# Sampling with whole-array products, and the mean subtracted in the copies instead of in the patches

## What was changed

- `offsets` multiplies with 128 columns of weights instead of 36, so tanh and `select` work on 128 rows instead of 36 (the rows beyond 36 meet zeros in `select_sample`), and `sums` takes 32 rows of each quarter instead of 27 (the mask is zero in the last five).
- The mean is no longer subtracted from the patches. Rows of the mean are written by 32 small transfers into the patches of taps outside the image and samples beyond the last; the copies compute `(sum - mean) / std` (DVE) or `sum / std - mean / std` (ACT). The mask loses its dependence on the set and shot.
- POOL does nothing in `sample`: DVE makes all three spreads of a set. ACT copies banks 0, 2 and 3, DVE bank 1.
- The rows of the mean are made in `prepare` before the convolutions, not after the first; the bias table is loaded by ACT's queue instead of SP's.

```diff
@@ -44,6 +44,7 @@
 STORE = PER * SET
 FULL = NS // STORE
 LEFT_OVER = NS - FULL * STORE
+OFFSETS = (SETS - 1) * SET + C
 STORES = FULL + 1
 
 TERMS = ((0, 0), (0, 1), (0, 2), (1, 0), (1, 1), (2, 0))
@@ -150,7 +151,7 @@
         bias_scaled = sems("bias_scaled")
         diag_ok, conv_mm, conv_out = sems("diag_ok"), sems("conv_mm"), sems("conv_out")
         features_zeroed = sems("features_zeroed")
-        rows_mm, rows_out, feat_ready = sems("rows_mm"), sems("rows_out"), sems("feat_ready")
+        rows_mm, feat_ready = sems("rows_mm"), sems("feat_ready")
         FIRST = 4
         PARAMS = 5
 
@@ -177,7 +178,7 @@
                 for dst, src in ((gmat, d["group_mean"]), (ident, d["identity"])):
                     sp.dma_start(dst[:], src).then_inc(consts_in, DMA)
                 front.load(sp, d)
-                sp.dma_start(kept.bias[:], d["bias_table"]).then_inc(kept.bias_in, DMA)
+                front.load_means(sp)
                 sp.wait_ge(third_part, BY_DVE)
                 sp.wait_ge(third_by_dve, WH - BY_DVE)
                 sp.dma_start(d["qw_parts"].rearrange("p c t -> c p t"), parts[:]).then_inc(front.q_stored, DMA)
@@ -249,7 +250,10 @@
                 dve.wait_ge(consts_in, 2 * DMA)
                 step(dve.tensor_scalar(diag[:], ident[:], group[:, 0:1], None, ALU.mult))
                 assert count[0] == TO_DIAG
-
+                dve.tensor_copy(front.mean[:], group[:, 0:1])
+                dve.tensor_scalar(front.minus[:], group[:, 0:1], front.rstd[:, 0:1], -1.0, ALU.mult, ALU.mult)
+                dve.wait_ge(rows_mm, 1)
+                dve.tensor_copy(front.mean_rows[:], gps[:, 512 - C:]).then_inc(front.mean_ok, 1)
 
                 dve.wait_ge(zeroed, 3)
 
@@ -273,8 +277,6 @@
                 dve.tensor_copy(c2[:, 1:, 1:], conv_ps(RS // 2, RS // 2)).then_inc(conv_out, 1)
                 for i in range(BY_DVE, WH):
                     third(dve, i, third_by_dve)
-                dve.wait_ge(rows_mm, 1)
-                dve.tensor_copy(front.mean_rows[:], qps[:, 0, 0:C]).then_inc(rows_out, 1)
 
             @block.scalar
             def _(act):
@@ -282,6 +284,7 @@
                 for dst, src in ((wq[:], d["wq_t"]), (small[:, 0:1], d["bq"]), (small[:, 1:2], d["gamma"]),
                                  (small[:, 2:3], d["beta"]), (taps[:], d["conv_taps"])):
                     act.dma_start(dst, src).then_inc(params_in, DMA)
+                act.dma_start(kept.bias[:], d["bias_table"]).then_inc(kept.bias_in, DMA)
                 act.wait_ge(dve_done, TO_VAR)
                 act.activation(std[:], var[:], ACT.Sqrt).then_inc(gn_sqrt, 1)
                 act.wait_ge(zeroed, 3)
@@ -333,12 +336,11 @@
                     last.then_inc(conv_mm, 1)
 
                 pe.wait_ge(dve_done, TO_DIAG)
+                pe.wait_ge(ones_set, 1)
+                pe.matmul(gps[:, 512 - C:], ones[:], diag[:], start=True, stop=True).then_inc(rows_mm, 1)
                 pe.wait_ge(q_padded, WH)
+                pe.wait_ge(front.mean_ok, 1)
                 convolve(0, qpad, PE_ROWS, RS - PE_ROWS, RS)
-                pe.wait_ge(ones_set, 1)
-
-                pe.wait_ge(q_kept, 1)
-                pe.matmul(qps[:, 0, 0:C], ones[:], diag[:], start=True, stop=True).then_inc(rows_mm, 1)
                 pe.wait_ge(conv_out, 1)
                 convolve(1, c1, 0, RS // 2, RS // 2)
                 pe.wait_ge(conv_out, 2)
@@ -355,12 +357,15 @@
         m = Memory(nc, stack)
         self.by_group = m.sb("features_by_group", [C, GROUPS, NW])
         self.mean_rows = m.sb("mean_rows", [C, C])
+        self.mean_ok = sems("mean_rows_ok")
+        self.mean = m.sb("gn_mean", [C, 1])
         self.rstd = m.sb("gn_rstd", [C, 1])
-        self.mask = m.sb("own_sample", [C, SETS, SHOTS, SC])
+        self.minus = m.sb("gn_minus_mean_by_std", [C, 1])
+        self.mask = m.sb("own_sample", [C, SC])
         self.tap_offsets = m.sb("tap_offsets", [C, 2])
         self.patch = m.sb("patch", [C, SETS, SHOTS, C])
-        self.offw = m.sb("off_w_t", [C, 2, SETS * SET])
-        self.select = m.sb("select_sample", [SET, SHOTS, C])
+        self.offw = m.sb("off_w_t", [C, 2, OFFSETS])
+        self.select = m.sb("select_sample", [C, SHOTS, C])
 
         self.q_parts = m.sb("q_window_parts", [C, 3, PIX], BF16)
         self.q_stored = sems("qw_stored")
@@ -380,6 +385,32 @@
         for i in range(self.PIECES):
             sp.dma_start(self.patch[:, self.piece(i)], d["patches"][:, self.piece(i)]).then_inc(self.patch_in[i], DMA)
 
+    def beyond(self):
+
+        yield from ((0, slice(32 * r, 32 * r + 3 * SC), slice(0, SHOTS)) for r in range(RS // (SHOTS * SC)))
+        for s in [RS - 1, *range(0, NS, RS)]:
+            q, i = divmod(s, SET)
+            r, k, j = i // (SHOTS * SC), i // SC % SHOTS, i % SC
+            step = SC if s == RS - 1 else 3 * SC
+            first = 32 * r + j + (step if s == 0 else 0)
+            yield q, slice(first, 32 * r + j + 2 * step + 1, step), slice(k, k + 1)
+
+    def patch_count(self, i):
+
+        return DMA * (1 + sum(self.piece_of(q) == i for q, _, _ in self.beyond()))
+
+    def load_means(self, sp):
+
+        sp.wait_ge(self.mean_ok, 1)
+        waited = set()
+        for q, rows, shots in self.beyond():
+            i = self.piece_of(q)
+            if i not in waited:
+                sp.wait_ge(self.patch_in[i], DMA)
+                waited.add(i)
+            n, count = len(range(*rows.indices(C))), shots.stop - shots.start
+            sp.dma_start(self.patch[rows, q, shots], self.mean_rows[0:n].unsqueeze(1).to_broadcast([n, count, C])).then_inc(self.patch_in[i], DMA)
+
 
 def sample(nc, d, kept, front, sems):
 
@@ -392,30 +423,22 @@
         m = Memory(nc, stack)
         QW = GROUPS * NW
         RING, CONSTS = 3, 4
-        POOL_FROM = 4
+        BY_ACT = (0, 2, 3)
         HALVES = 2
         coef = m.sb("coef", [C, RING, SHOTS, GROUPS, NW])
         shift = m.sb("shift", [C, 2, 2, SHOTS * QW])
         spread = m.sb("spread", [C, RING, SHOTS, GROUPS, NW, SC])
         out_sb = m.sb("samples_sb", [C, 2, NW, STORE])
-        tanhs = m.sb("offset_tanh", [SET, 2, 2 * QW])
-        ops = [m.ps(f"off_ps{u}", [SET, 512]) for u in range(2)]
+        tanhs = m.sb("offset_tanh", [C, 2, 2 * QW])
+        ops = [m.ps(f"off_ps{u}", [C, 512]) for u in range(2)]
         wide = m.ps("off_of_taps_ps", [C, 4, 256])
         sps = [m.ps(f"samples_ps{r}", [C, 512]) for r in range(TILES)]
 
         off_mm, tanh_done, select_mm, abs_done = sems("off_mm"), sems("tanh_done"), sems("select_mm"), sems("abs_done")
         hat_done, coef_ok = sems("hat_done"), sems("coef_ok")
-        patch_ok = sems("patch_ok")
-        spread_dve, spread_pool = sems("spread_dve"), sems("spread_pool")
+        spread_dve = sems("spread_dve")
         half_mm, act_out, dve_out = sems("half_mm"), sems("samples_out_act"), sems("samples_out_dve")
         stored = [sems(f"samples_stored{u}") for u in range(2)]
-
-        def by_pool(q):
-            return max(q + 1 - POOL_FROM, 0)
-
-        def by_dve(q):
-
-            return SHOTS * (q + 1) - by_pool(q)
 
         def spread_shot(eng, q, k, done):
             if q >= RING:
@@ -424,7 +447,7 @@
             eng.wait_ge(coef_ok, q + 1)
             shape = [C, QW, SC]
             weights = coef[:, q % RING, k].rearrange("p g w -> p (g w)").unsqueeze(2).to_broadcast(shape)
-            mask = front.mask[:, q, k].unsqueeze(1).to_broadcast(shape)
+            mask = front.mask[:].unsqueeze(1).to_broadcast(shape)
             eng.tensor_tensor(spread[:, q % RING, k].rearrange("p g w s -> p (g w) s"), weights, mask, ALU.mult).then_inc(done, 1)
 
         def move_out(eng, copy, q, r, done):
@@ -442,8 +465,8 @@
             def _(sp):
                 for u in range(STORES):
                     sets = min(PER * (u + 1), SETS)
-                    sp.wait_ge(act_out, 2 * sets)
-                    sp.wait_ge(dve_out, 2 * sets)
+                    sp.wait_ge(act_out, len(BY_ACT) * sets)
+                    sp.wait_ge(dve_out, sets)
                     if u < FULL:
                         sp.dma_start(d["samples"][u], out_sb[:, u % 2]).then_inc(stored[u % 2], DMA)
                     else:
@@ -452,29 +475,13 @@
                     sp.wait_ge(stored[u], DMA * STORES // 2)
                 sp.wait_ge(front.q_stored, DMA)
 
-            @block.gpsimd
-            def _(pool):
-
-                def centre(i):
-                    pool.wait_ge(front.patch_in[i], DMA)
-                    patches = front.patch[:, front.piece(i)].rearrange("p q k c -> p (q k) c")
-                    count = SHOTS * (front.FIRST_SETS[i + 1] - front.FIRST_SETS[i])
-                    pool.tensor_tensor(patches, patches, front.mean_rows[:].unsqueeze(1).to_broadcast([C, count, C]),
-                                       ALU.subtract).then_inc(patch_ok, 1)
-
-                pool.wait_ge(front.consts_in, CONSTS * DMA)
-                for i in range(front.PIECES):
```

(38 more changed lines are left out.)

## The program it belongs to

```python
def _gn(v, G=32, eps=1e-05):
    g = v.reshape(B_, G, C_ // G, H_, W_)
    m = jnp.mean(g, axis=(2, 3, 4), keepdims=True)
    s = jnp.var(g, axis=(2, 3, 4), keepdims=True)
    return ((g - m) / jnp.sqrt(s + eps)).reshape(v.shape)

x = x + _L0_conv_ref(_gn(x), ...)
# inside _L0_conv_ref, x is the normed image; o: features of three strided 3x3 convolutions
o = _conv1x1(gelu(o), off_w)                  # 2 offsets for each of NS = 784 samples, NW = 49 windows, 2 groups
off = jnp.tanh(o) * ranges * FACTOR
gy = ((off_y + grid_y + 1) * 0.5 * (H - 1))   # likewise gx
def gather(yi, xi, wgt):
    m = ((xi >= 0) & (xi < W) & (yi >= 0) & (yi < H))   # outside the image a tap gives 0
    return take(val, idx) * (m * wgt)
samp = gather(y0, x0, (1 - wy) * (1 - wx)) + gather(y0, x0 + 1, (1 - wy) * wx) \
     + gather(y0 + 1, x0, wy * (1 - wx)) + gather(y0 + 1, x0 + 1, wy * wx)
k, v = _conv1x1(samp, Wk, bk), _conv1x1(samp, Wv, bv)     # attention of each window over its 784 samples follows
```

## Baseline

| | |
|---|---|
| median of 3 runs | 1442.37 us (1442.11 to 1443.36) |
| profiled execution | 1442.65 us, span 1440.9 us of its slowest core |
| PE, DVE, ACT, POOL busy | 91%, 69%, 56%, 16% of the span |
| first sums to last copies of `sample` | about 69 to 198 us |
| HBM read / written | 42.22 / 24.49 MB |

### Its profile

The page is one execution under the profiler, slowest core; times in us unless marked ns, Lnnn a source line. Parts: engine busy times, 40 slices in busy tenths (PEclk is TensorE's granted clock), DMA queues, the critical chain, the costliest instruction groups (busy, mean ns, idle before and its releaser), DMA issues. The chain is left out here.

```text
span 1440.9 us, 27748 instructions; the slowest of 8 cores (1435.1 to 1440.9 us)
## 1 busy us (share of the span) xinstructions
PE 1316.7 (91%) x10686; PEld 738.2 (51%) x10686; DVE 996.1 (69%) x1930; ACT 813.4 (56%) x1409; POOL 237.7 (16%) x268
## 2 busy tenths in 40 slices
PE   3499955999999999999988889999999999989999
PEld 2377743777777777777755123333333333323444
DVE  5544435777777777777745789889898798823663
ACT  2333323766666666666645126666666666676552
POOL 4701113232323232222212400000000000000000
PEclk9655557999999999999988659999999999999999
DMA  9222459767676767676504500000000000001000
GB/s 304 115 102 101 192 163 223 188 147 183 152 185 150 187 148 178 156 176 159 128 7 113 155 0 1 6 1 6 7 1 7 1 18 18 1 6 28 6 6 12
DMA packets 114317, 134.74 MB, mean 94 GB/s; under 512 B 24243, under 2 KB 111711, under 8 KB 112775
## 3 DMA queue, kind: packets, MB, share of 16 engines
q1 hardware_dynamic: 113322, 132.21, 34.5%
q10 hardware_dynamic: 864, 0.77, 0.2%
HBM read 42.22 MB, written 24.49 MB: 46 GB/s over the span
## 5 line engine op out<-in xcount | busy, mean ns | idle before, releaser
L1622 DVE TENSOR_REDUCE maxima_of_parts<-max_ps 128x1 f32<-128x448 f32 x686 | 383.8, 617 | 51.7 <-PE max_ps L1480 44.7
L1678 ACT ACTIVATE weights<-s_ps 128x768 f32<-128x768 f32 (+1 forms) x400 | 308.7, 823 | 147.4 <-PE s_ps L1495 146.9
L958 DVE CUSTOM_DVE_ANT_1 minus_logits<-logits_ps,bias_table 128x784 f32<-128x784 f32 x196 | 189.9, 970 | 78.6 <-PE logits_ps L836 78.6
L1480 PE MATMUL max_ps<-k_stack,q_stack 96*128 96x448 bf16 (+1 forms) x728 | 237.0, 378 | 3.1 <-DVE maxima_of_parts L1622 2.9
L1067 ACT ACTIVATE probs<-minus_logits,minus_max 128x784 f32<-128x784 f32 x196 | 185.6, 947 | 88.2 <-DVE minus_max L958 88.2
L1495 PE MATMUL s_ps<-q_stack,k_stack 99*128 99x384 bf16 (+1 forms) x800 | 197.7, 334 | 6.7 <-ACT weights L1678 5.9
L1508 PE MATMUL sums_ps<-weights,values 128*32 128x384 f32 (+1 forms) x1600 | 175.8, 511 | 0.7 <-ACT weights L1678 0.3
L716 DVE COPY probs_turned<-turned_ps 128x512 f32<-128x512 f32 x196 | 135.3, 690 | 49.1 <-PE turned_ps L860 49.1
L860 PE MATMUL turned_ps<-identity_w,probs 128*128 128x128 f32 x1176 | 163.6, 275 | 1.3 <-ACT probs L1067 0.9
L1480 PEld LDWEIGHTS max_ps<-k_stack,q_stack 96*128 96x128 bf16 (+1 forms) x728 | 66.6, 97 | 170.2 <-DVE maxima_of_parts L1622 133.2
L860 PEld LDWEIGHTS turned_ps<-identity_w,probs 128*128 128x128 f32 x1176 | 133.6, 141 | 32.3 <-issue 23.7
(11 more groups left out here) (220 smaller groups left out, 1523.3 us busy)
## 6 DMA issues: line engine op xcount, KB each, us to landing
k_window_stack<-k_window_parts SPq DMA_DIRECT2D x294, 196.0 KB, 4.1
scratch_samples<-samples_sb SPq DMA_DIRECT2D x5, 3528.0 KB, 11.6
samp<-scratch_samples SPq DMA_DIRECT2D x49, 360.0 KB, 3.1
bias_table<-in_bias_table SPq DMA_DIRECT2D x1, 5408.0 KB, 34.5
q_window_stack<-scratch_qw_parts SPq DMA_DIRECT2D x42, 112.0 KB, 3.9
k_stack<-w SPq DMA_DIRECT2D x42, 112.0 KB, 2.3
patch<-in_patches SPq DMA_DIRECT2D x3, 1152.0 KB, 17.4
scratch_qw_parts<-q_window_parts SPq DMA_DIRECT2D x1, 2352.0 KB, 7.2
```

Of the source, the lines that this page charges most:

```text
L958: dve.tensor_tensor_reduce(out=logit[:, g].rearrange("p (h r c) -> p h r c", h=2, c=RS), in0=wide_bank("logits", n, g)[:, :, 0:HS].rearran ...
L1480: last = pe.matmul(bank[size * place_of:size * place_of + size, 0:ROWT], qs[u][0:KD, j, first:first + size], ks[u][0:KD, j, keys], start=T ...
L1622: dve.tensor_reduce(most[:, half, i, kc:kc + 1], bank[:, 0:ROWT], AX.X, ALU.max).then_inc(max_out, 1)
L1678: act.activation(prob[:, k % RING, :, 0:width], sps[s % 2][:, :, 0:width], ACT.Exp, scale=float(HC ** -0.5)).then_inc(weights_ok, 1)
```

## A guess before measuring

The prediction took sampling to be bound by PE, busy throughout at granted clock 0.50. Its terms summed as 1442 - 12 (start) - 53 (sampling sets) + 4 (hand-over to the windows) = 1381 us, range 1364 to 1432.

## Timing with the edit

The kernel now needs 3.5% less time.

The kernel now takes 1392.83 us (median of 4 runs, 1392.21 to 1393.71), against 1442.76 us beside it: a ratio of 0.9654, 95% interval 0.9638 to 0.9671. So it is 50 us faster, 11 us less than the predicted 61. The profiled execution took 1392.21 us, its slowest core spans 1390.4 us.

The account below looks back on a forecast made before the run.

Parts of the forecast that it names:

- main term: Sampling sets: PE's granted clock goes from 0.50 to 1.00 with fuller products, 22 x 2.4 = 53 us less.
- the start: Start of sampling: without POOL work, first sums start near 57 us instead of 69.00, minus 12 us.
- fuller products raise the clock: Sampling on PE: selection and offsets filling all rows and columns, sums 64 rows at a time, bring clock 1.00.
- The period: Time per sampling set: 4.0 us, from PE about 3.3, ACT's copies, shifts and tanh, DVE about 3.2, plus hand-overs.
- The sampling term: The 22 sampling sets: each 2.4 us shorter at the higher clock, 53 us less in all.
- The mean's small transfers should stay off the path: Transfers writing the mean, with the bias table on ACT's queue: expected to stay off the path, no time in the sum.
- The hand-over to the windows: From sampling to the windows: faster stores crowd it, where transfers already end the wait, plus 4 us.
- The fallback: Whole kernel if the clock stays 0.50: only the start is gained, less some 2 us for wider weight loads, 1432 us.
- strongest way to slower: Clock stays; bias table and 32 small mean transfers hold first sums beyond 69 us, about 1448 us; slower had 0.03.

## Afterwards

### Why the prediction was right in its main term and wrong in the start

The main cause of the gain is the granted clock of PE in the sampling sets. It went from 0.50 to 1.00 (1.2 to 2.4 GHz), the period of a set fell from 6.4 to 3.88 us, and first sums to last copies took 84.1 us instead of 132.3: 48.3 of the 50.5 us between the two profiled cores. With the new widths taken out and all the rest of the change kept, the kernel took 1442.7 us at clock 0.50, no faster than before. The Trainium skill, in "TensorE: Matmul & The Clock Gate", Part 1, says that the default state is throttled and that activity releases the throttle. The traces agree in part: from 0.50 the clock rose to 1.00 on every core in the first full-width offsets and selections. But in the kernel before it stayed at 0.50 with PE busy 20.00 of 20 us, and that measurement decides: here it was not enough that PE was busy, and the widths of the products made the difference.

**The prediction that fuller products raise the clock: held, with a condition that it lacked.** It took fill alone as the cause. With the full products alone in the old kernel the time was 1449.1 us, 0.4% above before: one core of eight had its high clock early and spanned 1386.5 us, the others rose late or not at all. There the clock had risen in the first offsets and selections, to 1.00 on six cores and 0.81 on two, and was lost again while PE waited 13 us before its first sums, for spreads that DVE made beside POOL's subtraction of the mean. With full products and all transfers of the mean put into the sampling stage, waits of 2.7 to 4.9 us at the same place dropped a clock that was at 1.00 on all eight cores, six stayed at 0.50, and the kernel took 1444.0 and 1445.5 us. With the first ten transfers moved ahead again and the waits down to 0.5 to 1.1 us, all eight cores were at 1.00 in the steady sets and it took 1387.8 us. So the gain needs both parts of the change: the widths, and a start that leaves PE no long gap. Between 1.1 and 2.7 us no wait was measured; of the cores that fell, the two that rose again had waited 3.75 and 3.56 us, so the length does not tell which ones do. The old kernel with full products but without the subtraction on POOL was not tried, so the part of POOL's work rests on the wait and not on a run that took it away alone.

**Which widths: not asked by the prediction, which listed all.** With offsets, tanh and selection narrow again and 32-row sums, 1442.1 us at clock 0.50; with 27-row sums and the rest full, 1393.5 us at 1.00. So it is selection and offsets that matter. Full width at the start alone was not tried. In the last sets, which have no offsets or selections left, the clock fell back on all eight cores of the new kernel with sums still to run: 48 of them took 1.31 us and a later 48 took 2.64 (timeline, core 4; granted clock 0.66 in 148 to 149 us, 0.50 after).

```profile
143.93 1.31 PE L508 MATMUL samples_ps<-spread,patch 32*64 32x147 f32 x48
...
148.00 2.64 PE L508 MATMUL samples_ps<-spread,patch 32*64 32x147 f32 x48 [0.61 <-DVE spread L451]
```

PE also waited up to 1.4 us between those sums, so this does not show that the widths alone hold the clock.

**The period, forecast 4.0 us: 3.88, near, but from other parts.** The forecast had 3.3 us of work for each of three nearly equal engines and put the rest down to hand-overs. By their busy shares PE has 3.7 us a set, ACT 3.2 and DVE 2.9: PE's need was set some 0.4 us too low and the hand-overs too high, so that the sum came near is in part luck. Full clock did not halve the period where PE was busy throughout either: it was 6.7 us at 0.50 and 3.63 at 1.00 with the same products. What is left of the hand-overs is one loop through ACT (timeline after):

```profile
111.29 0.32 ACT L533 ACTIVATE offset_tanh<-off_ps 128x196 f32<-128x196 f32 x1
...
111.67 1.26 PE L493 MATMUL off_of_taps_ps<-offset_tanh,select_sample 128*128 128x196 f32 x6 [0.18 <-ACT offset_tanh L533]
...
112.97 0.90 ACT L541 ACTIVATE shift<-off_of_taps_ps,tap_offsets 128x294 f32<-128x294 f32 x2 [0.66 <-PE off_of_taps_ps L493]
...
113.91 1.39 ACT L545 ACTIVATE samples_sb<-samples_ps,gn_minus_mean_by_std,gn_rstd 128x441 f32<-128x441 f32 x2
...
115.18 0.31 ACT L533 ACTIVATE offset_tanh<-off_ps 128x196 f32<-128x196 f32 x1
```

Tanh, selection, the two shifts, two copies and the next tanh follow each other: 115.18 - 111.29 = 3.89 us, while PE is busy 19.07 of 20 us. The copy that ACT took over from DVE lies in this loop. In the old kernel with full products, two copies on each of ACT and DVE and POOL making a spread, the one core at 1.00 did a set in 3.63 us, with PE busy 20.00 of 20 us. The new share of the work is thus no part of the gain in the period; it seems to cost some 0.25 us a set. That is read from this one core, and no run moved the copy alone.

**The sampling term, forecast -53 us: -48.3.** The mechanism was right and the size off by 5 us, for a reason of counting: 22 times the difference of the steady periods takes every set as steady. The last ones have no offsets or selection left, and that seems to shorten them more where PE alone sets the pace: 132.3 us before are 20.7 periods of 6.4, 84.1 us after are 21.7 of 3.88.

**The start, forecast -12 us: -1.0. This is the step that failed.** The forecast took the start of the stage as given and looked only at what came behind it. Behind it the gain was there: from offsets to first sums 7.8 us instead of 20.1. But the stage itself began 11.3 us later. "The mean's small transfers should stay off the path" was the wrong step: their issue took SP 22.6 us for 32, the store of the queries stood behind them, and the next stage waits for that, from 50.5 (features ready) to 60.2. With 22 of them moved behind the start, the first sums came at 60.4 us on the mean of eight cores, for 66.1, and the kernel gained 5.1 us more (1387.8 for 1392.8; against their own runs of before, ratios 0.9616 and 0.9654). The convolution on DVE is slower too, 14.47 us for 16 passes instead of 5.89, with POOL at work beside it through most of that time, and the features are ready 2 us later (50.5 for 48.6). In the changed kernel that is hidden behind the wait for SP; with 22 transfers moved, the stage began at 52.0 us, still 3 us later than before, and this may be part of it. The Trainium skill, in "SBUF — State Buffer", Terms, has DVE and GpSimd (POOL) arbitrate for one shared port pair. The trace fits that; no run here took POOL's passes beside the convolution away to show it.

**The hand-over to the windows, forecast +4 us: +0.3.** Faster stores did not crowd it: from the last copies to the first product it took 16.6 us, for 16.3.

**The fallback, 1432 us if the clock stays: too low.** At half clock the kernels took 1442 to 1449 us. The change as made had no start gain to keep, and the wider offsets and selections cost 0.3 us a set (a period of 6.7 for 6.4), some 7 us in all, where the forecast had 2. Its strongest way to slower had the clock stay down and small transfers and the bias table hold the first sums beyond 69 us, 1448 us. Full products without the rest of the change took 1449.1 us, but that the numbers meet is luck: its first sums came at 68.8 on the core read, as before, and the longer period made the loss.

### What to carry to other kernels

Where the profile shows PE fully busy at a granted clock of 0.50, try the fill of its products: here zero-padding the operands of offsets and selection to 128 x 128 left the streamed columns at 98 and 196 and let the clock go from 0.50 to 1.00, but without a start free of long waits it cost 0.4%. So look at the start of the stage on every core, not the slowest alone: a wait between the products that raise the clock and the steady ones can lose it for the whole stage, and then the same kernel shows two groups of cores some 55 us apart. Count the issue time of many small transfers (0.7 us each here) into the end of the block that issues them.

### What was not expected of the hardware

- At half clock with PE busy 20.00 of 20 us and full-array offsets and selection, the clock rose at no fixed time: on one core at 72 to 73 us, on another at 151 (to 0.81), on three cores not before 200. Once up, no core fell back while its sets still had selections; in the last sums all of them did.
- Waits of PE of 2.7 to 4.9 us at clock 1.00 were followed, on six cores, by 0.50 for the rest of the sets, some 135 to 140 us, with PE busy throughout the steady ones. Waits of 0.5 to 1.1 us at the same place were not followed by a fall.
- Padding the sums from 27 to 32 rows changed neither time nor clock (1393.5 us against 1392.8), while 36 instead of 128 rows in the selection and 36 instead of 128 columns in the offsets cost 49 us.
